# A two-layer convolution and state-space kernel: groups of four states in the B and C ring, products in pairs, fc1 in two steps, and ScalarE's transfers on SyncE

## The diff under test

B and C are loaded in groups of four slots instead of two, in rings that still have eight. GpSimd multiplies two slots by one instruction. Totals run six slots behind instead of four. The last matmul of fc1, which waits for the first gelu, is a step of its own at slot 23, and fc2 moves from slot 24 to 26. The load of x, the shifts and the store of B and C are issued by SyncE between its group loads.

```diff
-RING, RGRP = 8, 2
+RING, RGRP = 8, 4
...
-LEAD_DRV, LEAD_EXP, LAG = 1, 6, 4
+LEAD_DRV, LEAD_EXP, LAG = 1, 6, 6
...
-F_Z, F_ZC, F_CONV, F_SILU, F_BC, F_BCC, F_STORE, F_DT, F_ABS, F_E, F_LN = 0, 1, 2, 7, 8, 9, 10, 10, 11, 12, 13
+F_Z, F_ZC, F_CONV, F_SILU, F_BC, F_BCC, F_DT, F_ABS, F_E, F_LN = 0, 1, 2, 7, 8, 9, 10, 11, 12, 13
...
-B_FC1, B_GELU, B_FC2, B_XI, B_XK = 20, 22, 24, 28, 29
-U_LOADX, U_HAT, U_MEAN, U_CEN, U_SQ, U_VAR, U_RSTD, U_XG, U_XN, U_SHIFT = 0, 3, 4, 5, 6, 7, 8, 12, 14, 15
-U_XG1, U_WOUT, U_FIN, U_RES = 29, 29, 31, 1
+B_FC1, B_GELU, B_FC1L, B_FC2, B_XI, B_XK = 20, 22, 23, 26, 28, 29
+U_HAT, U_MEAN, U_CEN, U_SQ, U_VAR, U_RSTD, U_XG, U_XN = 3, 4, 5, 6, 7, 8, 12, 14
+U_XG1, U_WOUT, U_FIN, U_RES = 30, 29, 31, 1
+S_LOADX, S_STORE, S_SHIFT = 0, 20, (28, 40)
...
 @block.sync
+            def load_x(u):
+                wait(sp, u_xg, NJ * u)
+                sp.sem_inc(q_turn, 1)
+                sp.dma_start(xl[:, :].rearrange("p (a j t) -> p a j t", a=1, j=NJ),
+                              x1s[bass.ds(u, 1)].rearrange("u p j t -> p u j t")).then_inc(u_xl, 16)
+
+            def shift(u, j):
+
+                sp.wait_ge(u_xn, u * NJ + (j + 1))
+                for c in range(2):
+                    own, other = slice(c * DM, c * DM + DM), slice((1 - c) * DM, (1 - c) * DM + DM)
+                    sp.dma_start(xn[other, j, c, 1:3 + T], xn[own, j, c, 0:2 + T]).then_inc(u_shift[j], 16)
+
+            def bc_store(u, j):
+
+                s = 2 * u + j
+                sp.wait_ge(p_bcc, s + 1)
+                sp.dma_start(bcd[j].rearrange("c w n t -> (c w n) t"), bct[:, :]).then_inc(p_bcst, 16)
...
+            def beside(u, g):
+
+                slot = g * RGRP
+                if exists(u + 1):
+                    if slot == S_LOADX:
+                        load_x(u + 1)
+                    for j in range(NJ):
+                        if slot == S_SHIFT[j]:
+                            shift(u + 1, j)
+                for j in range(2):
+                    fu, fj = next_of(u, j)
+                    if slot == j * NQ + S_STORE and exists(fu):
+                        bc_store(fu, fj)
+
             def turn(b, t, v):
                 load_res(v)
-                for g in range(late):
+                for g in range(whole):
                     load_bc(v + 1, g)
-                store_out(b, t, v)
-                for g in range(late, whole):
-                    load_bc(v + 1, g)
-
+                    beside(v + 1, g)
+                    if g == late:
+                        store_out(b, t, v)
...
 @block.gpsimd
-            def product(u, q):
+            def products(u, q):
+
                 g = u * (2 * NQ) + q
-                r = q % DEEP
-                pool.wait_ge(q_scan, g + 1)
-                if q % 2 == 1:
-                    pool.tensor_tensor(init[:, q - 1:q + 1], hst[:, r - 1:r + 1, T - 1:T].rearrange("p r a -> p (r a)"),
-                                       keepc[:, :].to_broadcast([P, 2]), ALU.mult)
+                r = slice(q % DEEP, q % DEEP + 2)
+                pool.wait_ge(q_scan, g + 2)
+                pool.tensor_tensor(init[:, q:q + 2], hst[:, r, T - 1:T].rearrange("p r a -> p (r a)"),
+                                   keepc[:, :].to_broadcast([P, 2]), ALU.mult)
                 if q % RGRP == 0:
                     pool.wait_ge(q_cload[q // RGRP % NGRP], 16 * (2 * NQ // RING * u + q // RING + 1))
                 if not (isinstance(u, int) and u == 0 and q < DEEP):
-                    pool.wait_ge(q_sum, g - (DEEP - 1))
-                pool.tensor_tensor(prod[:, r, :], hst[:, r, :], crep[:, q % RING, :], ALU.mult).then_inc(q_prod, 1)
+                    pool.wait_ge(q_sum, g + 2 - DEEP)
+                pool.tensor_tensor(prod[:, r, :], hst[:, r, :], crep[:, q % RING:q % RING + 2, :],
+                                   ALU.mult).then_inc(q_prod, 2)
...
-                        if exists(u):
-                            product(u, j * NQ + s)
+                        if s % 2 and exists(u):
+                            products(u, j * NQ + s - 1)
...
 @block.scalar: its load_x, shift and bc_store, and the calls of them, are gone
...
 @block.tensor
-                for h, c, dst in ((0, 0, W[0]), (0, 1, W[1]), (1, 0, V), (1, 1, W[0])):
-                    if h * c:
-                        pe.wait_ge(p_g1, s + 1)
+                for h, c, dst in ((0, 0, W[0]), (0, 1, W[1]), (1, 0, V)):
...
+            def fc1_last(u, j):
+                pe.wait_ge(p_g1, 2 * u + j + 1)
+                pe.matmul(W[0], wfc1[DM:P, P:2 * P], yn[DM:P, :], start=True, stop=True).then_inc(p_f1, 1)
...
-                            for step, at in ((out_proj, B_OUTP), (y_var, B_YVAR), (fc1, B_FC1), (fc2, B_FC2)):
+                            for step, at in ((out_proj, B_OUTP), (y_var, B_YVAR), (fc1, B_FC1), (fc1_last, B_FC1L), (fc2, B_FC2)):
```

More of the change, by code:

```diff
@@ L308, in store_out @@
                              fin[:, :, :].rearrange("p (a j) t -> p a j t", a=1)).then_inc(u_out, 16)
+            def load_x(u):
[12 more added lines that the diff above has]
+                sp.dma_start(bcd[j].rearrange("c w n t -> (c w n) t"), bct[:, :]).then_inc(p_bcst, 16)
             whole = 2 * NQ // RGRP
             late = whole * 3 // 4
+            def beside(u, g):
[10 more added lines that the diff above has]
+                        bc_store(fu, fj)
             def turn(b, t, v):
                 load_res(v)
-                for g in range(late):
+                for g in range(whole):
                     load_bc(v + 1, g)
-                store_out(b, t, v)
-                for g in range(late, whole):
-                    load_bc(v + 1, g)
+                    beside(v + 1, g)
+                    if g == late:
+                        store_out(b, t, v)
+            load_x(0)
+            shift(0, 0)
+            bc_store(0, 0)
+            shift(0, 1)
             for g in range(whole):
                 load_bc(0, g)
+                beside(0, g)
             with sp.Fori(0, NB - 1) as b:
@@ L325, in _ @@
                     turn(b, t, sp.snap(b * UPB + t))
-            with sp.Fori(0, UPB - 1) as t:
+            with sp.Fori(0, UPB - 2) as t:
                 turn(NB - 1, t, sp.snap(t + (NB - 1) * UPB))
+            turn(NB - 1, UPB - 2, NU - 2)
             load_res(NU - 1)
@@ L470, in _ @@
             act.preload_act_table_set(EXP_LN)
[L472 to L475, removed]
             def norm_hat(u):
@@ L513, in norm_out @@
                 ins.then_inc(u_xn, 1)
[L515 to L520, removed]
             W2 = PS[:, W_BANK:W_BANK + 2, :].rearrange("p a t -> p (a t)")
@@ L565, in bc_copy @@
                 act.activation(bct[:, :], PS[0:2 * 2 * NS, W_BANK, :], ACT.Copy).then_inc(p_bcc, 1)
[L567 to L572, removed]
             def y_copy(u, j):
@@ L631, in emit @@
                             for step, at in ((z_copy, F_ZC), (silus, F_SILU), (dt_abs, F_ABS), (dt_exp, F_E),
-                                             (dt_log, F_LN), (bc_copy, F_BCC), (bc_store, F_STORE)):
+                                             (dt_log, F_LN), (bc_copy, F_BCC)):
                                 if s == at:
@@ L639, in emit @@
                         if j == 0 and exists(u + 1):
-                            for step, at in ((load_x, U_LOADX), (norm_hat, U_HAT), (norm_sq, U_SQ), (norm_rstd, U_RSTD)):
+                            for step, at in ((norm_hat, U_HAT), (norm_sq, U_SQ), (norm_rstd, U_RSTD)):
                                 if s == at:
@@ L646, in emit @@
                                 norm_out(u + 1, 0)
-                            if s == U_SHIFT:
-                                shift(u + 1, 0)
                         if s == B_XK and exists(fu):
@@ L655, in emit @@
                                 norm_out(u + 1, 1)
-                            if s == U_XG1 + 2 and exists(u + 1):
-                                shift(u + 1, 1)
                             if s == U_FIN and exists(u - 1):
```

## The program it belongs to

```python
xz = x @ W_in.T; xc, z = xz[..., :DI], xz[..., DI:]            # DI = 128, NS = 16
xc = silu(causal_depthwise_conv(xc, W_conv) + b_conv)
dt = softplus(x_dbl[..., :RK] @ W_dt.T + b_dt)                 # x_dbl = xc @ W_xproj.T
Bm, Cm = x_dbl[..., RK:RK + NS], x_dbl[..., RK + NS:]
h = exp(dt * A) * h + dt * Bm * xc                             # for each pixel, 128 x 16 states
y = sum_n(h * Cm) + xc * D_par                                 # then y * silu(z) @ W_outp.T
yn = gelu(layernorm(ym) @ W_fc1.T + b_fc1) @ W_fc2.T + b_fc2   # + skip * xs
out = x + silu(batchnorm(concat(yn) @ W_out))
```

## The kernel as it stood

| what | value |
|---|---|
| median of three runs | 18101.67 us (18082.38 to 18108.58) |
| the profiled execution, its own time | 18081.22 us |
| its span in the profile | 18079.6 us |
| DVE (VectorE) busy | 17290.4 us, 96% |
| PE (TensorE) busy | 14730.2 us, 81% |
| POOL (GpSimd) busy | 13384.5 us, 74% |
| ACT (ScalarE) busy | 12172.7 us, 67% |
| scans, L1093, 8,192 of them | 10446.4 us, 1275 ns each |
| products, L383, 8,192 of them | 10509.8 us, 1289 ns each |
| DMA | mean 266 GB/s over the span, 278 to 284 GB/s in most slices of stage C |

### Its profile

How to read it: one execution, slowest core, us unless ns; L and a number is a source line. 1 busy time by engine, 2 the same in 40 slices (tenths; PEclk the granted TensorE clock), 3 DMA queues, 4 the chain that set the end, 5 groups by cost and what they waited for, 6 DMA issues and landing times.

```text
span 18079.6 us, 195402 instructions
## 1 busy us (share of the span) xinstructions
PE 14730.2 (81%) x32306; PEld 5519.8 (31%) x32306; DVE 17290.4 (96%) x19618; ACT 12172.7 (67%) x16084; POOL 13384.5 (74%) x14289
## 2 busy tenths in 40 slices
PE   1777888888888888888888888888888888888888
PEld 0332333333333333333333333333333333333332
DVE  8888999999999999999999999999999999999999
ACT  0113777777777777777777777777777777777776
POOL 0002888888888888888888888888888888888887
PEclk9898888898889888888888889888888888899988
DMA  4324888888888888888888888888888888888887
GB/s 173 113 109 153 281 282 278 282 280 283 280 283 282 282 282 281 279 279 280 280 281 280 283 278 284 278 282 282 281 280 281 282 281 280 279 284 283 285 277 259
DMA packets 1353745, 4807.92 MB, mean 266 GB/s; under 512 B 157016, under 2 KB 157536, under 8 KB 1337312
## 3 DMA queue, kind: packets, MB, share of 16 engines
q1 hardware_dynamic: 1256416, 4572.24, 74.7%
q10 hardware_dynamic: 79872, 168.09, 2.9%
q0 software_dynamic: 17408, 67.11, 1.0%
HBM read 4571.69 MB, written 167.77 MB: 262 GB/s over the span
## 4 chain that ended last, share of the span: by engine, by line
DVE 26%; issue 24%; ACT 21%; PE 16%; POOL 10%; DVEq 1%; ACTq 1%; DMA 1%; POOLq 0%; SPq 0%
DVE arena L1093 14%; ACT arena L619 8%; PE PS L829 7%; POOL arena L383 7%; DVE arena L1022 4%; DVE PS L1084 3%; PE PS L817 2%; PE PS L800 2%; POOL rlu L389 2%; PE PS L826 2%; ACT wlog L559 2%; PE PS L809 1%; ACT vab L557 1%; ACT L589 1%; ACT arena L589 1%
## 5 line engine op out<-in xcount | busy, mean ns | idle before, releaser
L383 POOL TENSOR_TENSOR arena<-arena 128x512 f32<-128x512 f32 x8192 | 10509.8, 1289 | 1343.3 <-DVE arena L1093 920.3
L1093 DVE TENSOR_TENSOR_SCAN arena<-arena,init,PS 128x512 f32<-128x512 f32 x8192 | 10446.4, 1275 | 0.2
L829 PE MATMUL PS<-arena,ident 128*128 128x512 f32 x16384 | 8185.1, 633 | 581.5 <-POOL arena L383 581.4
L619 ACT ACTIVATE arena<-dt,aneg 128x512 f32<-128x512 f32 x8192 | 5489.8, 713 | 1242.0 <-DVE arena L1093 1146.2
L1084 DVE TENSOR_TENSOR PS<-arena,PS 128x512 f32<-128x512 f32 x8192 | 5580.8, 681 | 114.6 <-DVE PS L1060 105.4
L829 PEld LDWEIGHTS PS<-arena,ident 128*128 128x128 f32 x16384 | 3172.1, 202 | 5507.5 <-issue 3740.5
L800 PE MATMUL PS<-yn,wfc 64*128 64x512 f32 x2048 | 1328.8, 975 | 1543.4 <-ACT arena L589 865.9
L377 POOL TENSOR_TENSOR init<-arena,keepc 128x2 f32<-128x2 f32 x4096 | 915.3, 223 | 1132.9 <-DVE arena L1093 1128.9
L356 POOL DMA_DIRECT2D x_scratch<-arena x64 | 48.4, 756 | 1577.1 <-DVEq L1026 1542.9
L716 PE MATMUL PS<-arena,dgw 128*128 128x512 f32 x2048 | 936.9, 618 | 316.6 <-DVE dgw L1008 169.7
L826 PE MATMUL PS<-xc,dgd 128*128 128x512 f32 x1024 | 896.5, 972 | 364.8 <-DVE yz L1101 364.8
(11 more groups left out here) (152 smaller groups left out, 13246.3 us busy)
## 6 DMA issues: line engine op xcount, KB each, us to landing
arena<-bc_scratch SPq DMA_DIRECT2D x8192, 512.0 KB, 5.0
xn<-xn ACTq DMA_DIRECT2D x512, 128.5 KB, 4.0
arena<-in_x SPq DMA_DIRECT2D x64, 1024.0 KB, 4.7
x_scratch<-arena POOLq DMA_DIRECT2D x64, 1024.0 KB, 4.6
xl<-x_scratch ACTq DMA_DIRECT2D x128, 512.0 KB, 7.1
arena<-x_scratch SPq DMA_DIRECT2D x128, 512.0 KB, 5.6
out_y<-fin SPq DMA_DIRECT2D x128, 512.0 KB, 6.0
arena<-in_x SPq DMA_DIRECT2D x48, 1152.0 KB, 5.0
```

Source lines behind the costliest of these rows:

```text
L383: pool.tensor_tensor(prod[:, r, :], hst[:, r, :], crep[:, q % RING, :], ALU.mult).then_inc(q_prod, 1)
L619: act.activation(decay[:, q % DEEP, :], dt[:, j, c * T:(c + 1) * T], ACT.Exp, scale=aneg[:, n:n + 1]).then_inc(q_exp, 1)
L829: pe.matmul(PS[:, Y_BANK, :], ident[:, :], prod[:, q % DEEP, :], start=False, stop=(n == NS - 1), skip_group_check=True).then_inc(q_sum, 1)
L1093: dve.tensor_tensor_scan(hst[:, q % DEEP, :], decay[:, q % DEEP, :], PS[:, drive_bank(q), :], init[:, q:q + 1], ALU.mult, ALU.add).then_in ...
```

## Forecast, written ahead of the run

The prediction took VectorE to bound the kernel from about 1,700 us to the end. 18,102 less 280 us ahead of mix_in plus 130 us at the B ring gave about 17,950 us, range 17,730 to 18,380.

## Measured

New time over old: 1.0821, so slower.

The changed kernel takes 19,581.68 us (median of four, 19,543.43 to 19,639.49) against 18,104.42 us: a ratio of 1.0821, 95% interval 1.0792 to 1.0851. It is 8.2% slower; the prediction, 17,950 us, was on the other side of the kernel before.

A forecast was written before the change was run, and what follows sets the result against it.

The forecast's parts named there:

- The change adds no VectorE work and takes none away: On VectorE, which bounds the kernel: the change can gain at most the 366 us idle ahead of mix_in, 2.0%.
- I expect 1.5 to 3 us back per unit: VectorE's wait ahead of mix_in for fc2 shrinks by say 2.2 us a unit, 128 x 2.2 = 280 us.
- GpSimd's wait for the totals: TensorE's block in fc1 held GpSimd for 2.29 us; GpSimd's pairs would no longer run into it as early.
- an earlier gelu: ScalarE loses seven transfer issues a unit, some 0.5 us each by estimate, so the gelu starts perhaps 1 us earlier.
- The ring's 130 us: B ring: a B group's window shrinks from 11.8 to 8.3 us, so some drives wait, 1 us a unit, 130 us.
- The way named for the slower side: B ring: every fourth of 2,048 B groups 1.3 us late adds 670 us against 280 gained, 18,490 us; slower had 0.33.
- 6.5 us alone and 8 us behind a C group: Landing of a 1 MB group, 5.0 us before the change: 6.5 us alone, 8 us or more behind a C group.

## Review

### Why the prediction was wrong

The prediction was 17,950 us, made of a gain of 280 us ahead of mix_in and a loss of 130 us at the B ring. The kernel took 19,581.68 us against 18,104.42 us, 1,477 us more. Two causes made it slower, each shown by runs: the place of VectorE's main loop in its code, 824 us, and the lag of six slots between the scans and the totals, 838 us. A gain of 246 us in the rest of the change stands against them:

| what | how measured | us |
|---|---|---|
| place of VectorE's main loop | 15 idle instructions put ahead of it: 19,581.68 to 18,757.56 | +824 |
| products in pairs | then single products: 18,757.56 to 18,702.11 | +55 |
| lag of six slots | then a lag of four: 18,702.11 to 17,863.99 | +838 |
| what is left of the change | that kernel against the kernel before it, 18,109.91 | -246 |

The rows add up to 1,471 us; the two sets of runs had 18,082.4 and 18,109.9 us for the kernel before. They are steps in this order; the pairs, for one, were not timed with the lag of four. The last row holds groups of four, fc1 in two steps and the transfers moved from ScalarE to SyncE together; none of them was timed alone against the kernel before.

**The step that failed first was a cost that the sum did not have: where the loop's code lies.** Groups of four halve the waits for B, so VectorE's program has 15 instructions fewer ahead of its main loop. The wait in the records is 875.2 us at the branch back, 125 times, 7.0 us each, with 663 instruction transfers against 39. With 15 idle instructions ahead of the loop it was gone and the time fell by 824 us; with 241 ahead of the loop of the kernel before, and nothing of the change, that kernel lost 968 us. So the cause is the place, not the loop's length or anything in it. The Trainium skill, "Runtime: NRT & Kernel Launch", section "Instruction fetch mechanics", states that a taken branch whose target is outside the window of code held on chip "forces a DMA fetch of the target page before execution can continue". The trace agrees: two instruction transfers start within each of the 125 waits. The Trainium skill puts the blocks, in the same section, at 16 KiB; the transfers here are of 8,192 bytes, and the measurement decides. Which blocks were held at each instruction was not traced, so the exact rule of the place stays open.

**"The change adds no VectorE work and takes none away"** was right for the number of instructions that do work (19,618 both times) and wrong for the gain and the loss drawn from it. Busy time grew by 343 us, since xhat doubled from 730 to 1,462 ns and dt*xc went from 788 to 978 ns. With single products xhat was 733 ns again, so the pairs are its cause. For dt*xc they are not in the mean: with the loop in place it was 851 ns with pairs and 951 ns without them. But what holds it is the same. With pairs each of 254 xhat started while GpSimd ran one, and ended 0.54 to 0.55 us after it; with single products 253 of 254 met none. Of 511 dt*xc 128 still met an instruction of GpSimd then and took 1.76 us on average, and the 383 others took 0.68 us. The Trainium skill, "SBUF — State Buffer", section "SBUF: two separate sides", tells of a port pair that VectorE with two SBUF inputs and GpSimd hold exclusively, for a whole instruction. The trace agrees: those that met one ended a nearly constant 0.55 us after it, with few exceptions among dt*xc. Undoing the pairs gained only 55 us, as waits for B and for the norm grew by 123 us.

**"I expect 1.5 to 3 us back per unit" ahead of mix_in** had the wrong sign: the wait of mix_in for fc2 went from 366 to 417 us, and to 458 us with the loop in place. GpSimd's wait for the totals, which the prediction expected to shrink, went from 387 to 602 us. The prediction itself noted that behind the first gelu the last matmul, the D term, five totals and fc2 keep their order, and still counted on an earlier gelu. The diff held the reason: with the lag of six one total (the prediction said two) fills the time in which TensorE waits for the gelu, and the D term and five totals stay behind it. With a lag of four the D term and four totals come ahead of the last matmul of fc1 and three stay behind; from y_norm to the end of fc2 it took 16.8 us in the median instead of 18.9 with the lag of six, single products both times, and the wait was 50 us over the whole run. A kernel with fc1 in two steps and the lag of four was thus 246 us faster than the kernel before. This fits a gain from splitting fc1 so that TensorE works during the gelu, but the split was not timed alone. The prediction gave the lag no price.

**The lag's cost was left out.** It moves the D term, the gate (y times silu(z)), the output projection and the totals later while GpSimd's ring of eight product slots stays, and GpSimd waited 1,073 us for TensorE with single products and the lag of six, 90 us with the lag of four. VectorE's waits ahead of mix_in, for B and ahead of y_norm fell with it from 862 to 90 us together. Shown is that the lag costs 838 us here; that the link runs through GpSimd, whose dt sums ScalarE's logarithm and then the norm wait for, is argued from the order of the programs. TensorE's granted clock, a mean of 0.876 over the run with the lag of six, was 0.920 with the lag of four; how much of the 838 us goes by way of it was not separated. In the kernel before, with fc1 whole, the lag alone cost 939 us, with 1,241 us of VectorE waiting for the totals ahead of the gate.

**The ring's 130 us** were nearly right as a wait, 152 us in the records (288 drives, at most 1.6 us each), but not as a cost: with the loop in place and groups of two the wait was 0.5 us and the time the same, 18,757.53 against 18,757.56 us, as the wait of mix_in for fc2 grew by 181 us. The way named for the slower side, every fourth B group 1.3 us late, did not occur: the measured wait is under a quarter of it. The kernel was slower, by other ways.

### What to carry to other kernels

Look at the number of instruction transfers and at idle time on "issue" at a loop's head before anything else is explained: an edit that removes a few instructions anywhere ahead of a long loop can cost 7 us a pass, and a few idle instructions ahead of the loop tell it from the edit's own effect. When one matmul is split off so that an in-order engine can work during a wait, count which steps stand ahead of the wait and which behind it in the new order; a constant that shifts the other steps can undo the split. And a wait that is removed is worth nothing while the next one in the same loop grows by as much.

### What the runs showed of the hardware

- The same loop of VectorE ran with a single instruction transfer between 2,000 and 17,800 us at one place and with five in nearly every pass at another: 7.0 us a pass for 323 instructions, 7.7 us for 338.
- Larger groups moved faster. In the changed kernel 4,740 MB took 65.0% of 19,563.5 us, 373 GB/s, mostly in groups of 1 MB; with groups of two and the rest of the change 4,740 MB took 76.0% of 18,751.8 us, 333 GB/s. A group of 1 MB landed in 5.5 us in the median; the prediction had 6.5 us alone and 8 us behind a C group.
- A pair of products by one instruction took 2,359 ns against 2 x 1,289 ns, 219 ns less for GpSimd, and made xhat on VectorE 732 ns longer.
- In all runs together xhat or dt*xc, both with two operands in SBUF, started 2,087 times while GpSimd ran one of its long instructions. In 2,031 cases it ended 0.54 to 0.57 us after that instruction; the other 56, all dt*xc, were not held up. One that met none took 0.73 us (xhat) or 0.68 us (dt*xc).
